# Four graph layers on one core: the softmax chain moved ahead in each step, and part of the normalisation moved from VectorE to ScalarE

## The diff under test

In the soft passes, at the steps where a group's chain is due, each engine takes the chain's part ahead of the step's other work: TensorE both products ahead of the next expansion, VectorE the scans ahead of the edges and the chain, the message and the weighing ahead of finding and adding, ScalarE the exponentials ahead of lowering the next step. In the node stages n2 to n5 the difference to the mean, the scaling, and the copy of the turned rows out of PSUM go from one VectorE instruction a half to ScalarE: 4 or 3 instructions for the first two, one for the copy.

```diff
@@ soft_pass, scalar, step
-                    if has(k, 1):
-                        lower(k + 1, i + 1)
-                        select(k + 1, (i + 1) % RING)
                     if i % SLOTS == 1 and has(k, -SLOTS - 1):
...
                         act.wait_ge(weights_ready, q + 1)
-                    if has(k, -LAG):
                         hand(k - LAG, (i - LAG) % RING)
                     if i % SLOTS == 0 and has(k, -SLOTS):
...
                         act.activation(fade[:, 0:1], decay[:, 1:2], ACT.Identity, bias=minus[0:H, 0:1]
                                        ).then_inc(weighed, 1)
+                    if has(k, 1):
+                        lower(k + 1, i + 1)
+                        select(k + 1, (i + 1) % RING)
+                    if i % SLOTS != 1 and has(k, -LAG):
+                        hand(k - LAG, (i - LAG) % RING)
@@ soft_pass, tensor, step
-                    if has(k, 1):
-                        expand(k + 1, (i + 1) % RING, g + (i + 1) // RING)
                     if i % SLOTS == 0 and has(k, -SLOTS):
...
                         pe.matmul(link_ps, of_head[:], ends[:].rearrange("p a j -> p (a j)"), start=True, stop=True
                                   ).then_inc(linked, 1)
+                        pe.wait_ge(links_ready, q + 1)
+                        pe.matmul(back_ps, to_head[:],
+                                  links[:, par, :].rearrange("h (a c) -> h a c", a=2)[:, :, 0:CHUNKS],
+                                  start=True, stop=True).then_inc(back, 1)
                     if i % SLOTS == 1 and has(k, -SLOTS - 1):
...
                         pe.transpose(fades_ps, fade[:], m.ident[0:H, 0:H]).then_inc(weights_turned, 1)
+                    if has(k, 1):
+                        expand(k + 1, (i + 1) % RING, g + (i + 1) // RING)
                     if has(k, 0):
...
                         ins.then_inc(scored, 1)
-                    if i % SLOTS == 0 and has(k, -SLOTS):
-
-                        pe.wait_ge(links_ready, q + 1)
-                        pe.matmul(back_ps, to_head[:],
-                                  links[:, par, :].rearrange("h (a c) -> h a c", a=2)[:, :, 0:CHUNKS],
-                                  start=True, stop=True).then_inc(back, 1)
@@ soft_pass, vector, step
+                    q, par = g * 2 + i // SLOTS - 1, (i // SLOTS + 1) % 2
+                    links_due = i % SLOTS == 0 and has(k, -SLOTS)
+                    if links_due:
+                        tops(q, par, g - 1 + i // SLOTS)
                     if has(k, 0):
                         dve.wait_ge(low_ready, k + 1)
                         dve.tensor_tensor(edge[:, i % 2, :], ps[:, i % 2, :], edge[:, i % 2, :],
                                           ALU.mult if attn else ALU.max).then_inc(edge_ready, 1)
-                    q, par = g * 2 + i // SLOTS - 1, (i // SLOTS + 1) % 2
-                    links_due = i % SLOTS == 0 and has(k, -SLOTS)
                     if links_due:
-                        tops(q, par, g - 1 + i // SLOTS)
+                        chain_tiles(q, par)
+                        if has(k, -LAG):
+                            messages(k - LAG, (i - LAG) % RING)
+                        weigh(q, par)
                     if has(k, 2):
                         find(k + 2, (i + 2) % RING, g + (i + 2) // RING)
...
-                        add(c, slot, (0, 1), at, group)
-                    if links_due:
-                        chain_tiles(q, par)
-                    if has(k, -LAG - 1):
-                        add(c, slot, (2, 3), at, group)
-                    if has(k, -LAG):
+                        add(c, slot, range(STEP), at, group)
+                    if has(k, -LAG) and not links_due:
...
                         messages(k - LAG, slot)
-                    if links_due:
-                        weigh(q, par)
@@ node stages
 def turned(v):
...
-    yield from v.link(v.dve.tensor_copy(v.yT, v.ps[:, v.half, 0:v.NB * P]))
+    yield from v.ask()
+
+def keep_turned(v, act):
+    return act.activation(v.yT, v.ps[:, v.half, 0:v.NB * P], ACT.Copy)
@@ normalise
-    yield from link(dve.tensor_scalar(mean, mean, 1.0 / D, None, ALU.mult))
-    yield from link(dve.tensor_tensor(out, x, wide(mean, D), ALU.subtract))
+    yield from link(dve.tensor_scalar(mean, mean, -1.0 / D, None, ALU.mult))
+    yield from v.ask()
...
     yield from v.ask()
     yield from link(dve.reciprocal(var, var))
-    yield from link(dve.tensor_tensor(out, out, wide(var, D), ALU.mult))
+    yield from v.ask()
+
+def centred(source):
+    def ask(v, act):
+        x = v.x if source is None else v.buf[source]
+        for t in range(v.NB):
+            ins = act.activation(v.y[:, t, :], x[:, t, :], ACT.Identity, bias=v.small[:, 0, t:t + 1])
+        return ins
+    return ask
...
+def scaled(v, act):
+    for t in range(v.NB):
+        ins = act.activation(v.y[:, t, :], v.y[:, t, :], ACT.Copy, scale=v.small[:, 1, t:t + 1])
+    return ins
...
+def normalising(source=None):
+    return [centred(source), root, scaled]
@@ build, the lists of what ScalarE is asked for
-[root]           # n2
+[*normalising(), keep_turned]
-[root, root]     # n3
+[keep_turned, *normalising("xl"), *normalising(), keep_turned]
-[exp_e, exp_tmp, root]   # n4
+[exp_e, exp_tmp, *normalising(), keep_turned]
-[tanh_y, root]   # n5
+[keep_turned, tanh_y, keep_turned, *normalising()]
```

More of the change, by code:

```diff
@@ L2459, in attention_in @@
         yield from add_row(v, v.buf["kv"][:, :, D:2 * D], 6, v.row[2][:])
-    node_stage(m, "n2", attention_in, [turn_into("y", 0), times(0, 2), times(1, 4), times(2, 6)], [root],
+    node_stage(m, "n2", attention_in, [turn_into("y", 0), times(0, 2), times(1, 4), times(2, 6)],
+               [*normalising(), keep_turned],
                acc=acc_of(D), features=a["x"], weights=[a["Wq"], a["Wk"], a["Wv"]],
@@ L2503, in build @@
     node_stage(m, "n3", attention_out,
-               [turn_into("y", 0), times(0, 2), turn_into("y", 0), times(1, 4), times(2, 6)], [root, root],
+               [turn_into("y", 0), times(0, 2), turn_into("y", 0), times(1, 4), times(2, 6)],
+               [keep_turned, *normalising("xl"), *normalising(), keep_turned],
                acc=acc_of(D + H), weights=[a["Wo"], a["Wl"], a["Wr"]],
@@ L2555, in exp_tmp @@
         return act.activation(v.tmp, v.tmp, ACT.Exp)
-    node_stage(m, "n4", gatv2_out, [turn_into("y", 0), times(0, 2)], [exp_e, exp_tmp, root],
+    node_stage(m, "n4", gatv2_out, [turn_into("y", 0), times(0, 2)], [exp_e, exp_tmp, *normalising(), keep_turned],
                acc=acc_of(RW), weights=[a["W_in"]], rows=[a["bias"]],
@@ L2585, in build @@
     node_stage(m, "n5", last_layer, [turn_into("y", 0), times(0, 2), turn_into("y", 0), times(1, 2)],
-               [tanh_y, root], acc=acc3, weights=[a["W_out"], a["W_lin"]],
+               [keep_turned, tanh_y, keep_turned, *normalising()], acc=acc3, weights=[a["W_out"], a["W_lin"]],
                rows=[a["b_out"], a["b_lin"]], stores=[(out, 0, D, "y")])
```

## The computation

```python
def _layernorm(x, axis=-1, eps=1e-05):
    m = jnp.mean(x, axis=axis, keepdims=True)
    v = jnp.var(x, axis=axis, keepdims=True)
    return (x - m) / jnp.sqrt(v + eps)

# layer 2, _L1_gnn_ref (8 heads); layer 3 has the same softmax over leaky_relu(xl[src] + xr[dst]) . att
scores = jnp.einsum('ehd,ehd->eh', q[origin], k[dest]) * scale * edge_weights
seg_max = jax.ops.segment_max(scores, origin, num_segments=n)
e = jnp.exp(scores - seg_max[origin])
denom = jax.ops.segment_sum(e, origin, num_segments=n)
weighted = (e / (denom[origin] + 1e-16))[..., None] * v[dest]
vals = jax.ops.segment_sum(weighted, origin, num_segments=n).reshape(n, DIM)
ln = _layernorm(vals @ Wo + bo) * gamma + beta

x = _layernorm(x + _L0_gnn_ref(...))   # GAT
x = _layernorm(x + _L1_gnn_ref(...))   # attention
x = _layernorm(x + _L2_gnn_ref(...))   # GATv2
x = _layernorm(x + _L3_gnn_ref(...))   # filter
```

## The kernel as it stood

| stretch, us from the span's start | what runs | PE busy | DVE busy | ACT busy | POOL busy | PE clock |
|---|---|---|---|---|---|---|
| 8030 to 8450 (420.00) | n2 | 182.84 | 303.62 | 33.79 | 73.28 | 0.70 |
| 8460 to 10890 (2430.00) | s2, attention | 1907.19 | 1520.85 | 679.34 | 1635.80 | 0.96 |
| 10900 to 11450 (550.00) | n3 | 152.73 | 449.75 | 9.19 | 0.00 | 0.60 |
| 11460 to 13990 (2530.00) | s3, GATv2 | 1980.26 | 1610.83 | 697.48 | 1736.62 | 0.97 |
| 13995 to 14345 (350.00) | n4 | 65.77 | 281.92 | 59.16 | 0.00 | 0.54 |
| 14360 to 16670 (2310.00) | s4, filter | 1765.19 | 1222.85 | 774.45 | 1722.25 | 0.81 |
| 16675 to 16942 (267.00) | n5 | 107.47 | 184.94 | 53.86 | 0.00 | 0.71 |

### Its profile

How to read it: one execution, slowest core, us unless ns; L and a number is a source line. 1 busy time by engine, 2 the same in 40 slices (tenths; PEclk the granted TensorE clock), 3 DMA queues, 4 the chain that set the end, 5 groups by cost and what they waited for, 6 DMA issues and landing times. The chain is left out here.

```text
span 16942.3 us, 345835 instructions
## 1 busy us (share of the span) xinstructions
PE 11214.8 (66%) x79557; PEld 9538.9 (56%) x79558; DVE 10133.7 (60%) x34846; ACT 3438.5 (20%) x9473; POOL 10337.0 (61%) x10474
## 2 busy tenths in 40 slices
PE   5656555457777666666478777627788772777774
PEld 4645544356666566565467666525666661555553
DVE  4578887634444455554766666686666667555555
ACT  0011111111111111111022222102222221333332
POOL 0057777567777677776266666406777760777771
PEclk6567777655555555555799999869999995888887
DMA  3200000122222333334344444412333342444343
GB/s 109 63 16 8 8 8 8 46 38 36 36 36 36 60 90 90 90 90 83 99 125 125 124 124 125 84 35 73 77 77 77 77 67 74 97 97 98 97 97 55
DMA packets 1346901, 1209.27 MB, mean 71 GB/s; under 512 B 460157, under 2 KB 1198401, under 8 KB 1344967
## 3 DMA queue, kind: packets, MB, share of 16 engines
q0 software_dynamic: 391168, 614.74, 16.8%
q1 hardware_dynamic: 731782, 491.27, 11.3%
q10 hardware_dynamic: 223808, 101.62, 2.2%
HBM read 1119.38 MB, written 133.79 MB: 74 GB/s over the span
## 5 line engine op out<-in xcount | busy, mean ns | idle before, releaser
L1149 POOL DMA_INDIRECT s_rows<-t_xl,s_rec x1760 | 1736.6, 987 | 1352.9 <-DMA s_rec<-src_slots 615.7
L1149 POOL DMA_INDIRECT s_rows<-t_kv,s_rec x1760 | 1716.5, 975 | 1141.9 <-issue 515.1
L2075 POOL DMA_INDIRECT s_rows<-t_h,s_idx x1760 | 1722.3, 979 | 964.7 <-issue 528.6
L1742 POOL DMA_INDIRECT s_rows<-t_ssrc,s_idx x1760 | 1695.1, 963 | 716.0 <-issue 535.2
L842 POOL DMA_INDIRECT rec_by_src<-sort_rec_out,sort_pos_i x1664 | 1733.8, 1042 | 621.0 <-issue 520.2
L1525 POOL DMA_INDIRECT s_rows<-t_gat,s_rec x1760 | 1728.8, 982 | 595.5 <-issue 535.6
L1427 DVE TENSOR_TENSOR acc<-acc,ps 128x136 f32 (+1 forms) x3520 | 1051.3, 299 | 685.1 <-PE ps L1312 207.4
L1312 PE MATMUL ps<-s_msg,s_sel 128*128 128x136 f32 (+1 forms) x7040 | 1084.3, 298 | 378.2 <-DVE acc L1427 153.9
L1249 PE MATMUL ps<-s_hot,own 128*128 128x128 bf16 x10560 | 1245.0, 230 | 0.1
L1312 PEld LDWEIGHTS ps<-s_msg,s_sel 128*128 128x128 f32 x7040 | 911.6, 193 | 490.2 <-issue 295.7
L1249 PEld LDWEIGHTS ps<-s_hot,own 128*128 x10560 | 964.6, 100 | 186.6 <-issue 0.7
(11 more groups left out here) (404 smaller groups left out, 25480.8 us busy)
## 6 DMA issues: line engine op xcount, KB each, us to landing
s_place<-place_rows SPq DMA_DIRECT2D x2200, 128.0 KB
s_attr<-attr_rows SPq DMA_DIRECT2D x1760, 25.0 KB
s_flags<-flag_rows SPq DMA_DIRECT2D x330, 128.0 KB
attr_rows<-in_edge_attr ACTq DMA_DIRECT2D x16, 2600.0 KB
tile_rec<-rec_rows SPq DMA_DIRECT2D x1872, 2.1 KB
s_rows<-t_ssrc,s_idx POOLq DMA_INDIRECT x1760
s_rows<-t_gat,s_rec POOLq DMA_INDIRECT x1760
s_rows<-t_kv,s_rec POOLq DMA_INDIRECT x1760
```

Source lines behind the costliest of these rows:

```text
L1149: pool.indirect_dma_start(out=rows[:, i, t, :], out_offset=None, in_=table, in_offset=bass.IndirectOffsetOnAxis(ap=other, axis=0)).then_in ...
L1742: pool.indirect_dma_start(out=rows[:, i, t, :], out_offset=None, in_=m.t_ssrc, in_offset=bass.IndirectOffsetOnAxis(ap=idx[:, i // SLOTS, a ...
L2075: pool.indirect_dma_start(out=rows[:, i, t, :], out_offset=None, in_=m.t_h3, in_offset=bass.IndirectOffsetOnAxis(ap=idx[:, i // SLOTS, (i ...
```

## Measured

New time over old: 0.9957, so close to no change.

The changed kernel takes 16875.62 us (16864.25 to 16881.72), the kernel before 16948.19 us beside it: a ratio of 0.9957, with a 95% interval of 0.9944 to 0.997. That is 73 us less, where 144 had been forecast. The two parts went opposite ways. The views of windows by stage (stretch, its length, busy time and instructions by engine, TensorE's clock, DMA share, GB/s) show it; a stage is cut at the first gather of a pass and at the first load or operation of a node stage.

The account below looks back on a forecast made before the run. GpSimd's gathers were taken to set the pace in the soft passes, VectorE and its chain of links in the node stages. 16944 - 175 + 35 gave about 16800 us, range 16590 to 16970.

Parts of the forecast that it names:

- 175 us gained in the two soft passes: Soft passes: estimated gain of 0.8 us a group of 2.2, with 110 groups in each of two passes.
- that second term: Node stages n2 to n5: ScalarE's small instructions and hand-overs lose 2.7 us a block, times 14 blocks: about 35 us.
- the stall it named: Soft passes: GpSimd's gathers wait once per group, 2.66 and 2.16 us, for the last step's message, which frees the row buffer.
- What was held back: Soft passes: adds moved behind the weighing delay the next group's first message, so the next gather soon waits for it.
- the places on TensorE and VectorE: Soft passes: product ahead of expansion and message ahead of adds let the last message start some 3 us earlier.
- ScalarE's new order: Soft passes: ScalarE lowers the next edges after the exponentials, listed among reasons not all is gained; no separate size.
- the strongest way to the other side: Soft passes: each group's first message 0.4 us later, 220 groups lose 90 us, total 17070 us; slower overall given 0.15.

## Afterwards

### Why the forecast had the direction right and the size wrong

The forecast was 16800 us, 144 less than before: 175 us gained in the two soft passes, 35 us lost in the four node stages. Measured were 16875.62 us, a ratio of 0.9957 (0.9944 to 0.997). **The main cause of the outcome: the reordering of the soft passes gains 164 us when run alone (16784.68 us, ratio 0.9899), and the work given to ScalarE in the node stages costs 91 of them.** The step that failed is the size of that second term: the forecast put 0.5 us a block on each normalisation with its turning, 35 us in all; it was 1.2 to 1.4 us, and the stages grew by 97 (91 by the medians of the kernels with and without this part).

- **The soft passes: right in the stall it named, near in sum.** The forecast read that GpSimd's gathers stall once a group, for the message of the group's last step, which stood behind adds on VectorE and behind the next expansion on TensorE. After the change the last message starts 1.16 us after the chain's ends, where it took 4.43, and s3 with its 110 groups is 107.8 us shorter: 0.98 us a group. In s2 it was 59.4 us, 0.54 us a group; together 167 us against the 175 forecast. That the sum came so near is partly luck: 0.8 us a group was one estimate for both passes, and neither had it.
- **What was held back in s2.** The forecast warned that the next group's first message would come to bind. In s2 it did: GpSimd's mean idle time before the gather that needs the last message fell from 2.40 to 0.66 us, and before the one that needs the next group's first it rose from 0.34 to 1.80. In s3 the stall went (1.87 to 0.31 us, which is the pause behind every gather) and the first message hardly bound (0.43 us); there the gathers themselves took 44 us longer in all. Why s2 keeps more of the wait (its rows are twice as wide and its chain has one more multiplication) was not tried.
- **What the forecast's reading of that gain left out.** It treated the places on TensorE and VectorE as two reliefs, and ScalarE's new order as a drawback. The three partial reorderings that were run all lose: without TensorE's move 17845.83 us (ratio 1.0522), without ScalarE's 17391.78 us (1.0261), TensorE's alone 17626.51 us (1.04). They lose at the place that the forecast named as the strongest way to the other side, a later first message of each group: GpSimd's mean idle time for it in s3 was 5.40, 3.16 and 3.44 us, where the forecast reckoned with 0.4 us more a group. The chain passes through all three engines. VectorE's move pushes its adds back and TensorE's its expansion, and an engine left in the old order waits for that pushed-back work before it does its part of the chain. Without TensorE's move it waited 3.64 us for the adds before it turned the weights. Without ScalarE's move the weights lay turned in PSUM from 12512.53 on and were copied at 12515.10, behind edges whose expansion TensorE had moved back. To count ScalarE's new order only as a cost was therefore wrong: its copy of the turned weights ahead of the next edges is needed. Whether the place of the exponentials costs or gives anything was not tried by itself, nor was leaving out VectorE's move alone.
- **The node stages: the wrong size, and why.** The term rested on one ScalarE copy of 128x128 in 0.28 us and on small instructions that overlap. But the difference and the scaling take their mean or factor from a tile, one value a partition, and each took 0.386 us in the median; seven took 2.15 us, so one follows the other every (2.15 - 0.386) / 6 = 0.294 us. Four need 0.386 + 3 x 0.294 = 1.27 us, where VectorE needed 0.69 us for the same half, and VectorE stands idle for it (1.29 us). From the mean to the sum of squares the chain of a block went from 2.36 to 2.93 us, and from the reciprocal to the transposes from 1.02 to 1.66. Some 0.6 us for each of ten such steps over the four stages, times 14 blocks, is 84 us, and the stages grew by 97. VectorE lost 87 us of work in n3, and the stage grew by 34: its busy time was not what bounded it, but the chain of links was. The forecast had that chain right and the length of its new links wrong.
- **It is the instructions and not the hand-overs.** With each set of four or three replaced by one plain copy and every hand-over kept (neither the mean nor the factor applied), the kernel took 16769.19 us, 106 us less. With only the copies of turned rows on ScalarE, one instruction a half, it took 16800.23 us, 15.5 us above the reordering alone, within overlapping intervals. How much of the loss is the number of instructions and how much the operand from a tile was not separated, as the plain copy takes both away.
- **The surcharge could be read in the trace before.** In the soft passes two ScalarE instructions of 8x1 stand next to each other, one that names no bias (an exponential) and one whose bias comes from a tile. The timeline of the kernel before has 0.18 and 0.29 us for them:

```profile
9523.09 0.18 ACT L1220 ACTIVATE s_decay<-s_decay 8x1 f32<-8x1 f32 x1
9523.31 0.29 ACT L1222 ACTIVATE s_fade<-s_decay,s_minus 8x1 f32<-8x1 f32 x1
```

That is 0.11 us more for the one with the operand. At 128x128 it is 0.08 us: an exponential of that size that reads SBUF without one took 0.31 us in that trace, against 0.386 in the changed kernel (the copy of 0.28 us reads PSUM). The Trainium skill, page "ScalarE: Activation LUTs", section "What ACT_TABLE_LOAD costs", gives for a tile of N columns 280 ns + 0.833 N with a bias taken from a tile, 186 ns + 0.833 N with constants, and an overlap of 93 ns between instructions in a row. Worked out from it, an estimate of 387 ns each and one every 294 ns: the trace agrees (386 and 294 ns).

With the node stages' 97 us in place of 35, and the passes' 167 in place of 175, the sum would have been 16944 - 167 + 97 = 16874 us. Two slips in the forecast's own sums are small beside this: 2.7 us times 14 blocks is 38 and not 35, and a stall every 22.5 us with 20.5 us of gathers leaves 2.0 us a group and not 2.2.

### What to carry to other kernels

Where a chain of links sets the pace, moving an operation to an idle engine pays only if its form there is as short as the one it leaves. Here one VectorE instruction with a broadcast operand (0.69 us) became four ScalarE ones (1.27 us), as each is given one value a partition, and the difference was paid in full, however idle the engine: 84 us worked out from the links, 91 to 97 measured. When a chain passes through several in-order engines, ask of each one what the others' moves push in its way. Here the whole reordering gained 164 us, and the three partial ones that were run lost 437 to 897. Where a buffer ring is freed by several messages in turn, check whether the next one binds when the first comes earlier, as it did in s2 and hardly in s3.

### What the runs showed of the hardware that was not expected

In the run with plain copies in place of the differences and scalings, a ScalarE copy of 128x512 from SBUF to SBUF took 0.63 us and one of 128x384 0.51, and two in a row 1.04, against 1.16 us for VectorE's pair of operations with a broadcast operand. With one instruction a half, the hand-over to ScalarE and back left VectorE idle for 0.62 us, in place of a pair that held the chain for 1.08 us where VectorE did the difference (10910.18 to 10911.26 in the run with only the copies of turned rows on ScalarE). The copy does no arithmetic, so this compares the time of the instructions and not the same work.
